# Start of a fused mLSTM and ragged-attention kernel: a packed norm tile, the first rows scaled by ScalarE, identity matmuls moved, loads reordered

**Profile.** How to read it: one execution, slowest core, us unless ns; L and a number is a source line. 1 busy time by engine, 2 the same in 40 slices (tenths; PEclk the granted TensorE clock), 3 DMA queues, 4 the chain that set the end, 5 groups by cost and what they waited for, 6 DMA issues and landing times.

```text
span 466.3 us, 9261 instructions
## 1 busy us (share of the span) xinstructions
PE 440.4 (94%) x3086; PEld 335.3 (72%) x3086; DVE 287.1 (62%) x845; ACT 293.5 (63%) x801; POOL 240.4 (52%) x402
## 2 busy tenths in 40 slices
...
GB/s 272 229 251 296 336 98 349 7 92 46 1 145 294 60 163 291 9 85 0 46 118 268 114 121 240 94 1 0 1 141 223 2 180 2 1 1 0 1 92 90
DMA packets 49619, 55.51 MB, mean 119 GB/s; under 512 B 2275, under 2 KB 35107, under 8 KB 49572
## 3 DMA queue, kind: packets, MB, share of 16 engines
...
## 4 chain that ended last, share of the span: by engine, by line
PE 80%; DVE 8%; POOL 3%; ACT 2%; issue 2%; DMA 2%; SPq 1%; DVEq 0%; ACTq 0%; POOLq 0%
PE gen L779 63%; PE attn L779 7%; PE gen L932 6%; PE gen L790 2%; DMA xn<-in_x 2%; POOL x_off L425 1%; DVE xr L606 1%; DVE um L593 1%; DVE stat L525 1%; DVE ustat L559 1%; DVE mb L552 1%; POOL u_rs L447 1%; DVE stat L612 1%; DVE xr L635 1%; DVE g_rows L544 1%
## 5 line engine op out<-in xcount | busy, mean ns | idle before, releaser
L483 POOL TENSOR_SCALAR prob<-prob,p_inv 128x256 f32<-128x256 f32 x128 | 62.8, 509 | 99.2 <-DVE p_inv L627 99.2
L622 DVE TENSOR_REDUCE neg_max<-attn 128x4 f32<-128x1024 f32 x32 | 39.0, 1219 | 61.2 <-PE attn L779 61.1
L747 ACT ACTIVATE prob<-attn,neg_max 128x256 f32<-128x256 f32 x128 | 58.9, 488 | 11.1 <-DVE neg_max L622 10.9
L779 PE MATMUL gen<-n,wk 128*128 128x256 f32 (+1 forms) x320 | 61.3, 339 | 0.0
L779 PE MATMUL gen<-wv,n 128*128 128x512 f32 x128 | 60.5, 595 | 0.0
L779 PE MATMUL gen<-vx,mb 128*128 128x129 f32 x384 | 52.8, 277 | 2.6 <-DVE mb L552 1.8
L779 PEld LDWEIGHTS gen<-n,wk 128*128 128x128 f32 x320 | 49.2, 191 | 7.5 <-issue 3.9
L779 PEld LDWEIGHTS gen<-vx,mb 128*128 128x128 f32 x384 | 48.0, 192 | 6.3 <-issue 3.9
L653 ACT ACTIVATE prob_t<-gen 128x512 f32<-128x512 f32 x64 | 37.8, 602 | 19.6 <-PE gen L932 19.2
L552 DVE SCALAR_TENSOR_TENSOR mb<-gen,mb 128x384 f32<-128x384 f32 x56 | 30.8, 553 | 28.2 <-PE gen L779 21.8
L653 ACT ACTIVATE um<-gen 128x258 f32<-128x258 f32 x64 | 24.6, 390 | 34.4 <-PE gen L779 34.0
...
## 6 DMA issues: line engine op xcount, KB each, us to landing
...
```

The source lines that it names most:

```text
L483: ins = pool.tensor_scalar(prob[:, b, s, u], prob[:, b, s, u], p_inv[:, b, j, u, i:i + 1], 1.0, ALU.mult, ALU.mult)
L622: dve.tensor_reduce(neg_max[:, b, j].rearrange("p u i -> p (u i)"), attn[n % 2][:].rearrange("p u (i k) -> p u i k", i=2), AX.X, ALU.max, ...
L747: ins = act.activation(prob[:, b, 2 * j + i, u], attn[n % 2][:, u, i * S:(i + 1) * S], ACT.Exp, bias=neg_max[:, b, j, u, i:i + 1], accum_o ...
L779: return pe.matmul(dst, lhs, rhs, start=first, stop=last, skip_group_check=True)
```

**Old kernel.**

| what | value |
|---|---|
| time, median of 3 (lowest to highest) | 468.61 us (468.57 to 468.96) |
| the profiled execution | 468.08 us, span 466.3 us |
| busy over the span | PE 440.4, ACT 293.5, DVE 287.1, POOL 240.4 us |
| 0 to 9 us | PE 0.00, DVE 6.18, ACT 1.28, POOL 5.70 us busy |
| 9 to 30 us | PE 19.51 of 21.00, DVE 10.74, ACT 8.41, POOL 9.16 us busy |
| 30 to 45 us | PE 11.57 of 15.00, DVE 12.51, DMA share 0.87 |
| 45 to 75 us | PE 25.84 of 30.00, DVE 29.37, DMA share 0.73 |
| 75 to 100 us | PE 23.94 of 25.00, DVE 14.89 |
| 100 to 240 us | PE 139.96 of 140.00 |
| 240 to 400 us | PE 159.88 of 160.00 |
| 400 to 430 us | PE 29.53 of 30.00, ACT 23.34 |
| 430 to 466 us | PE 30.20 of 36.00 |
| granted TensorE clock, every stretch | 1.00 |

**Computes.**

```python
# x, ctx: (16, 256, 512) f32
q = layernorm(x)                                  # eps 1e-5, no affine
gates = concat([q, ctx, ctx]) @ gate_kernels      # i and f gate, 4 heads
log_D = causal(cumsum(log_sigmoid(f))) + i        # (b, 4, 256, 256)
Dm = exp(log_D - rowmax(log_D))
Cm = (q_h @ k_h.T / sqrt(128)) * Dm               # k_h = v_h = ctx, per head
h  = (Cm / normalizer) @ v_h                      # then a layernorm per head
x1 = x + h
# second half: four blocks of 64 tokens; block e uses only m = 512 >> e features
for e in range(4):
    xm = layernorm(x1[:, 64*e:64*(e+1)])[..., :m]   # m = 512, 256, 128, 64
    q_e, k_e, v_e = (xm @ w[:, :m].T + b for w, b in ...)
out = x1 + project(softmax(q @ k.T * 512**-0.5) @ v)   # 8 heads of 64
```

**Modification.** It does four things. The third tile part of xn is packed: for the first 64 tokens of each batch, features 256 to 511 of both batches go to partitions 0 to 63 and 64 to 127 of one slot, so that nt transposes them with two 128-wide transposes in place of four 64-column matmuls; GpSimd makes three operations for a batch in place of two, and waits for its own in between for the second batch. For pair 0, ScalarE normalises x in place of GpSimd (new step `0.xq` of ScalarE, semaphore x0_ready). The identity matmuls are 17 ahead of the first transposes, 4 in place of 7 between them, and those before `1.gate`, `0.u` and `2.gate` are gone (7, 8 and 6); `0.warm.4` before `0.nt` and `3.warm.7` stay. Loads are issued in another order, and VectorE takes `1.scan` before `2.xs.1`.

```diff
 "tensor"
-0.xt.0.0 0.xt.0.1 0.warm.7 0.xt.1.0 0.xt.1.1 0.gate 1.xt.0.0 0.gsum 1.xt.0.1 1.xt.1.0 1.xt.1.1 1.warm.7 1.gate 0.cols 1.gsum
+0.warm.17 0.xt.0.0 0.xt.0.1 0.warm.4 0.xt.1.0 0.xt.1.1 0.gate 1.xt.0.0 0.gsum 1.xt.0.1 1.xt.1.0 1.xt.1.1 1.gate 0.cols 1.gsum
-0.sx.1.3 0.warm.8 0.u.0.0 ... 2.xt.1.1 2.warm.6 2.gate 2.gsum
+0.sx.1.3 0.u.0.0 ... 2.xt.1.1 2.gate 2.gsum
 "scalar"
-0.xt.0.0 0.xt.0.1 0.xt.1.0
+0.xq.0 0.xt.0.0 0.xq.1 0.xt.0.1 0.xt.1.0
 "vector"
-2.xs.0 1.lsg 2.xs.1 1.scan
+2.xs.0 1.lsg 1.scan 2.xs.1
 "gpsimd"
-0.xs.0 0.xq.0 0.xs.1 0.xq.1 1.xs.0 1.xq.0 1.xs.1 1.xq.1 0.sel.0 0.sel.1 2.xs.0 2.xq.0
+0.xs.0 0.xs.1 1.xs.0 1.xq.0 1.xs.1 1.xq.1 2.xs.0 2.xq.0 0.sel.0 0.sel.1
 "sync"
-0.ldkx.0 0.ldkx.1 0.ldvx.0 1.ldx.1 1.ldkx.0 2.ldx.0 1.ldkx.1 0.ldvx.1 0.ms 2.ldx.1 0.mb.0 0.mb.1 0.vecs 0.ldxr
-1.ms 2.ldkx.0 1.mb.0
+0.ldkx.0 0.ldkx.1 1.ldx.1 1.ldkx.0 1.ldkx.1 0.ldvx.0 0.ldvx.1 2.ldx.0 2.ldx.1 0.ms 0.mb.0 0.mb.1 0.vecs 0.ldxr
+1.ms 1.mb.0 2.ldkx.0
...
@@ gpsimd, xs
+                if p == 1:
+                    pool.wait_ge(x0_ready, b + 1)
@@ gpsimd, xn_step
-                for g, n in ((b * T, D), (b * T + 1, P)):
-                    ins = pool.tensor_scalar(xn[:, g, 0:n], xr[p % 2][:, g, 0:n], r12[:, 1, g:g + 1], off12[:, 1, g:g + 1], ALU.mult, ALU.add)
+                parts = ((b * T, slice(0, P), slice(0, P), slice(0, S)), (b * T + 1, slice(0, P), slice(0, P), slice(0, P)),
+                         (b * T, slice(0, TE), slice(b * TE, (b + 1) * TE), slice(S, D)))
+                for n, (g, rows, to, f) in enumerate(parts):
+                    ins = pool.tensor_scalar(xn[to, 0 if n == 2 else g, f], xr[p % 2][rows, g, f], r12[rows, 1, g:g + 1], off12[rows, 1, g:g + 1],
+                                             ALU.mult, ALU.add)
+                    if b == 1 and n == 1:
+                        own.link(ins)
                 ins.then_inc(xn_ready, 1)
+                if b == 1:
+                    pool.wait_ge(xn_ready, 2 * p + 2)
@@ scalar
+            def xq(p, b):
+                act.wait_ge(x_scaled, b + 1)
+                for g in range(b * T, (b + 1) * T):
+                    ins = add(x_of[p][:, g], x_of[p][:, g], x_off[:, g:g + 1], rstd[:, g:g + 1])
+                ins.then_inc(x0_ready, 1)
@@ tensor, xt
-                pe.wait_ge(xq_ready, 2 * p + b + 1)
+                pe.wait_ge(xq_ready if p else x0_ready, 2 * p - 1 + b if p else b + 1)
@@ tensor, gsum
+                if p == 0:
+                    pe.wait_ge(pool_consts, 2)
@@ tensor, nt
-                        for c in range(2):
-                            n = S + c * P + b * TE
-                            ins = mm(dst[:, n:n + TE], xn[:, b * T, (2 + c) * P:(3 + c) * P], ident[:, 0:TE], True, True)
+                        ins = pe.transpose(dst[:, S + b * P:S + (b + 1) * P], xn[:, 0, (2 + b) * P:(3 + b) * P], ident[:])
@@ tensor, before its list
-            pe.wait_ge(pool_consts, 2)
+            pe.wait_ge(pool_consts, 1)
```

More of the change, by code:

```diff
@@ L49 @@
     "tensor": """
[L50 to L73, removed]
+        0.warm.17 0.xt.0.0 0.xt.0.1 0.warm.4 0.xt.1.0 0.xt.1.1 0.gate 1.xt.0.0 0.gsum 1.xt.0.1 1.xt.1.0 1.xt.1.1 1.gate 0.cols 1.gsum 0.sx.0.0
@@ new lines @@
+        0.sx.0.1 0.sx.0.2 0.sx.0.3 0.sx.1.0 0.sx.1.1 0.sx.1.2 0.sx.1.3 0.u.0.0 0.u.0.1 0.u.0.2 0.u.0.3 0.u.1.0 2.xt.0.0 0.u.1.1 0.u.1.2 0.u.1.3
+        2.xt.0.1 2.xt.1.0 1.sx.0.0 1.cols 2.xt.1.1 2.gate 2.gsum 1.sx.0.1 1.u.0.0 1.sx.0.2 1.sx.0.3 1.sx.1.0 1.u.0.1 1.sx.1.1 1.sx.1.2 1.u.0.2 1.u.0.3
+        1.sx.1.3 1.u.1.0 1.u.1.1 1.u.1.2 0.warm.4 0.nt.0 0.nt.1 1.u.1.3 0.v.0 3.xt.0.0 0.k.0 0.q.0 3.xt.0.1 0.q.1 0.v.1 0.k.1 2.cols 0.v.2 0.k.2
+        0.s.0.0 2.sx.0.0 3.warm.7 3.xt.1.0 0.k.3 3.xt.1.1 0.v.3 2.sx.0.1 0.s.0.1 3.gate 0.s.1.0 1.nt.0 2.u.0.0 1.nt.1 0.s.1.1 3.gsum 0.pt.0.0 1.q.0
@@ new lines @@
+        1.k.0 1.q.1 2.sx.0.2 0.pt.0.1 1.k.1 0.pt.0.2 1.k.2 0.pt.0.3 1.s.0.0 1.k.3 0.pt.1.0 3.cols 0.pt.1.1 2.u.0.1 1.s.0.1 0.pt.1.2 2.sx.0.3 2.u.0.2
+        0.pt.1.3 0.pv.0 1.s.1.0 0.pv.1 1.s.1.1 2.sx.1.0 0.o.0 2.u.0.3 0.o.1 2.u.1.0 2.sx.1.1 1.v.0 2.sx.1.2 2.u.1.1 2.sx.1.3 1.pt.0.0 2.u.1.2 1.v.1
+        1.pt.0.1 2.u.1.3 4.xt.0.0 1.pt.0.2 4.xt.0.1 1.v.2 3.sx.0.0 1.pt.0.3 4.xt.1.0 1.pt.1.0 4.xt.1.1 1.pt.1.1 1.v.3 1.pt.1.2 4.gate 1.pv.0 1.pt.1.3
+        4.gsum 1.pv.1 3.u.0.0 3.sx.0.1 1.o.0 3.sx.0.2 1.o.1 3.u.0.1 3.sx.0.3 3.u.0.2 3.sx.1.0 3.u.0.3 3.sx.1.1 3.u.1.0 3.sx.1.2 2.nt.0 3.u.1.1
@@ new lines @@
+        3.sx.1.3 3.u.1.2 2.nt.1 3.u.1.3 2.v.0 2.q.0 2.v.1 2.k.0 2.q.1 2.s.0.0 2.k.1 2.v.2 2.k.2 5.xt.0.0 4.cols 2.k.3 5.xt.0.1 4.sx.0.0 2.v.3 2.s.0.1
+        5.xt.1.0 4.u.0.0 2.s.1.0 5.xt.1.1 3.nt.0 4.sx.0.1 3.nt.1 2.s.1.1 5.gate 3.q.0 3.k.0 2.pt.0.0 3.q.1 2.pt.0.1 3.k.1 4.u.0.1 3.k.2 2.pt.0.2
+        3.s.0.0 2.pt.0.3 3.k.3 2.pt.1.0 4.sx.0.2 5.gsum 2.pt.1.1 4.sx.0.3 2.pt.1.2 4.sx.1.0 2.pt.1.3 4.u.0.2 3.s.0.1 2.pv.0 3.s.1.0 2.pv.1 3.s.1.1
+        4.sx.1.1 2.o.0 5.cols 2.o.1 4.u.0.3 4.sx.1.2 4.u.1.0 3.pt.0.0 4.u.1.1 4.sx.1.3 3.v.0 4.u.1.2 3.pt.0.1 4.u.1.3 3.pt.0.2 6.xt.0.0 3.pt.0.3 3.v.1
@@ new lines @@
+        6.xt.0.1 3.v.2 3.pt.1.0 6.xt.1.0 3.v.3 3.pt.1.1 5.sx.0.0 3.pt.1.2 6.xt.1.1 3.pt.1.3 3.pv.0 6.gate 3.pv.1 6.gsum 5.sx.0.1 3.o.0 5.sx.0.2 3.o.1
+        5.u.0.0 4.nt.0 5.u.0.1 4.nt.1 5.sx.0.3 4.v.0 5.sx.1.0 5.u.0.2 5.sx.1.1 5.u.0.3 5.sx.1.2 5.u.1.0 4.v.1 5.sx.1.3 5.u.1.1 6.cols 5.u.1.2 7.xt.0.0
+        5.u.1.3 4.q.0 4.k.0 4.v.2 4.k.1 4.s.0.0 4.v.3 7.xt.0.1 4.q.1 7.xt.1.0 4.k.2 7.xt.1.1 4.k.3 6.sx.0.0 4.pt.0.0 4.s.0.1 7.gate 4.s.1.0 5.nt.0
+        6.sx.0.1 5.nt.1 4.s.1.1 4.pt.0.1 6.u.0.0 7.gsum 5.k.0 5.q.0 4.pt.0.2 5.q.1 6.sx.0.2 5.k.1 5.s.0.0 4.pt.0.3 6.sx.0.3 5.k.2 4.pt.1.0 5.k.3
@@ new lines @@
+        4.pt.1.1 6.u.0.1 4.pt.1.2 6.u.0.2 4.pt.1.3 5.s.0.1 4.pv.0 5.s.1.0 4.pv.1 5.s.1.1 6.sx.1.0 4.o.0 6.u.0.3 4.o.1 6.sx.1.1 6.u.1.0 5.v.0 6.sx.1.2
+        6.u.1.1 5.pt.0.0 7.cols 6.sx.1.3 5.pt.0.1 6.u.1.2 5.pt.0.2 6.u.1.3 5.v.1 5.pt.0.3 5.v.2 5.pt.1.0 5.v.3 5.pt.1.1 5.pt.1.2 7.sx.0.0 5.pt.1.3
+        5.pv.0 5.pv.1 7.sx.0.1 7.u.0.0 5.o.0 7.sx.0.2 5.o.1 7.u.0.1 7.sx.0.3 7.u.0.2 7.sx.1.0 7.u.0.3 6.nt.0 7.sx.1.1 7.u.1.0 7.sx.1.2 6.nt.1 7.u.1.1
+        7.sx.1.3 7.u.1.2 7.u.1.3 6.k.0 6.q.0 6.k.1 6.q.1 6.s.0.0 6.k.2 6.v.0 6.k.3 6.v.1 6.s.0.1 6.v.2 6.s.1.0 6.v.3 7.nt.0 7.nt.1 6.s.1.1 6.pt.0.0
@@ L74 @@
+        6.pt.0.1 7.q.0 7.k.0 6.pt.0.2 7.k.1 6.pt.0.3 7.s.0.0 6.pt.1.0 7.k.2 6.pt.1.1 7.q.1 7.k.3 6.pt.1.2 6.pv.0 7.s.0.1 6.pt.1.3 7.s.1.0 6.pv.1
+        7.s.1.1 7.pt.0.0 7.v.0 7.pt.0.1 7.v.1 7.pt.0.2 7.v.2 7.pt.0.3 6.o.0 7.pt.1.0 7.v.3 7.pt.1.1 6.o.1 7.pt.1.2 7.pt.1.3 7.pv.0 7.pv.1 7.o.0 7.o.1
     """,
     "scalar": """
-        0.xt.0.0 0.xt.0.1 0.xt.1.0 0.xt.1.1 0.gate 1.xt.0.0 0.gsum 1.xt.0.1 0.lsg 1.xt.1.0 1.xt.1.1 1.gate 0.cols 1.gsum 1.lsg 0.dec.0.0 0.dec.0.1
-        0.dec.0.2 0.dec.0.3 0.u.0.0 0.dec.1.0 0.u.0.1 0.dec.1.1 0.u.0.2 0.dec.1.2 0.u.0.3 0.dec.1.3 0.u.1.0 0.u.1.1 0.u.1.2 0.u.1.3 2.xt.0.0 1.cols
@@ L78 @@
[L78 to L97, removed]
@@ L98 @@
-        7.pt.0.1 7.pt.0.2 7.v.1 7.s.1.0 7.v.2 7.pt.0.3 7.s.1.1 7.v.3 7.pt.1.0 7.pt.1.1 7.pt.1.2 7.pt.1.3 7.pv.0 7.pv.1
+        0.xq.0 0.xt.0.0 0.xq.1 0.xt.0.1 0.xt.1.0 0.xt.1.1 0.gate 1.xt.0.0 0.gsum 1.xt.0.1 0.lsg 1.xt.1.0 1.xt.1.1 1.gate 0.cols 1.gsum 1.lsg 0.dec.0.0
+        0.dec.0.1 0.dec.0.2 0.dec.0.3 0.u.0.0 0.dec.1.0 0.u.0.1 0.dec.1.1 0.u.0.2 0.dec.1.2 0.u.0.3 0.dec.1.3 0.u.1.0 0.u.1.1 0.u.1.2 0.u.1.3 2.xt.0.0
+        1.cols 2.xt.0.1 2.xt.1.0 1.dec.0.0 1.dec.0.1 2.xt.1.1 2.gate 2.gsum 1.dec.0.2 1.dec.0.3 1.u.0.0 1.dec.1.0 2.lsg 1.dec.1.1 1.u.0.1 1.dec.1.2
@@ new lines @@
+        1.u.0.2 1.u.0.3 1.u.1.0 1.dec.1.3 1.u.1.1 1.u.1.2 0.nt.0 0.nt.1 3.xt.0.0 0.v.0 1.u.1.3 0.q.0 0.k.0 0.q.1 0.v.1 3.xt.0.1 0.v.2 0.k.1 0.k.2
+        2.cols 2.dec.0.0 0.k.3 2.dec.0.1 3.xt.1.0 3.xt.1.1 0.s.0.0 0.v.3 0.s.0.1 3.gate 1.nt.0 2.u.0.0 1.nt.1 3.gsum 0.s.1.0 0.s.1.1 1.q.0 3.lsg
+        0.pt.0.0 1.k.0 1.q.1 2.dec.0.2 2.dec.0.3 0.pt.0.1 2.dec.1.0 0.pt.0.2 1.k.1 0.pt.0.3 2.dec.1.1 1.k.2 2.dec.1.2 1.k.3 3.cols 0.pt.1.0 0.pt.1.1
+        1.s.0.0 2.u.0.1 0.pt.1.2 1.s.0.1 2.dec.1.3 0.pt.1.3 2.u.0.2 0.pv.0 3.dec.0.0 0.pv.1 1.s.1.0 1.s.1.1 2.u.0.3 2.u.1.0 3.dec.0.1 3.dec.0.2 1.v.0
@@ new lines @@
+        2.u.1.1 3.dec.0.3 2.u.1.2 1.pt.0.0 1.v.1 1.pt.0.1 2.u.1.3 3.dec.1.0 1.pt.0.2 4.xt.0.0 4.xt.0.1 1.v.2 1.pt.0.3 4.xt.1.0 1.pt.1.0 4.xt.1.1
+        1.pt.1.1 1.v.3 3.dec.1.1 4.gate 1.pt.1.2 1.pt.1.3 1.pv.0 4.gsum 1.pv.1 3.dec.1.2 3.u.0.0 4.lsg 3.dec.1.3 3.u.0.1 3.u.0.2 3.u.0.3 3.u.1.0
+        2.nt.0 3.u.1.1 3.u.1.2 2.nt.1 3.u.1.3 2.v.0 2.q.0 2.v.1 2.k.0 2.s.0.0 2.k.1 2.q.1 2.v.2 5.xt.0.0 4.cols 2.k.2 2.k.3 5.xt.0.1 4.dec.0.0
+        4.dec.0.1 4.dec.0.2 2.v.3 5.xt.1.0 4.u.0.0 2.s.0.1 5.xt.1.1 3.nt.0 3.nt.1 2.s.1.0 4.dec.0.3 5.gate 2.s.1.1 3.k.0 2.pt.0.0 4.dec.1.0 3.q.0
@@ new lines @@
+        3.q.1 4.dec.1.1 2.pt.0.1 4.dec.1.2 4.dec.1.3 3.k.1 2.pt.0.2 4.u.0.1 2.pt.0.3 3.k.2 2.pt.1.0 3.k.3 5.gsum 2.pt.1.1 2.pt.1.2 2.pt.1.3 3.s.0.0
```

(7 more changed lines are left out.)

32 lines of the change are left out of this document (18 added, 14 removed).

**Forecast.** TensorE was taken to bound 100 to 400 us, and loads, scans and identity matmuls the first 45 us. Gains of 3.9 (nt), 2.0 (start) and 1.3 us (u) sum to 7.2, so 461.4 us, range 458.0 to 465.5.

**After the run.** New time over old: 0.9857, so faster.

The changed kernel took 462.95 us (median of 4, 461.96 to 463.59) beside 468.78 us for the kernel before in the same series (median of 4, 468.57 to 469.74): ratio 0.9857, 95% interval 0.9827 to 0.9887, 5.8 us less. In a later series it took 462.07 us (median of 5) beside 469.53 us: ratio 0.9842, interval 0.9820 to 0.9866. So the gain is small, 1.4 or 1.6% of the time, and both ratios lie clear of 1.

A forecast was written before the change was run, and what follows sets the result against it.

The forecast's parts named there:

- 0.6 us less of TensorE per pair, five pairs and half of the rest, 3.9 us: In nt, eight 64-column records (0.85 us) become two transposes (0.22 us); pairs 0, 1 and 7 partly wait for others.
- GpSimd's third operation hardly matters: In the packed norm for nt, GpSimd's added operation was taken as nearly free, since GpSimd is not the limit there.
- The mask rows of pair 0 come about 2 us earlier too, because GpSimd no longer norms pair 0: At the start, pair 0's mask rows come about 2 us earlier; part of the 2 us counted for the start.
- The load lands 1.4 us earlier, and the statistic leaves the chain: At the start, pair 1's second x half lands earlier and VectorE's 1.30 us statistic leaves the chain; 2 us counted.
- Without the eight ahead of u another 1.3 us: Eight identity matmuls (2.05 us) precede um's first copy, for which ScalarE waits 1.68 us; removing them gains 1.3 us.
- The named way to a slower end: From 30 to 45 us TensorE's lower clock about doubles 11.57 us busy, ending near 473 us; slower given 0.04.

**Why the prediction was right in direction, and where its steps missed.**

Forecast were 7.2 us less: 3.9 from the packed tile, 2.0 from loads, norm and VectorE's order at the start, 1.3 from the eight identity matmuls ahead of u. Measured were 5.8 us less in the first series and 7.5 us in a later one. That the sum came near is in part luck: the packed tile gave about 1 us less than forecast and the start 1.7 us more.

**The main cause of the outcome.** The start gives most of it. With everything but the packed tile the kernel took 464.99 us beside 469.95, 5.0 us less; with the packed tile alone 467.10 us, 2.85 us less. Inside the start, it is chiefly the identity matmuls no longer standing ahead of work on the chain: with three groups of them put back (seven ahead of pair 1's gates, eight ahead of u, six ahead of pair 2's gates), the kernel lost 2.9 us again (465.00 against 462.07 in one series). The other 2 us of the start come from the loads, the norm on ScalarE, VectorE's order and the identity matmuls of pair 0's x together; no run takes these apart.

**"0.6 us less of TensorE per pair, five pairs and half of the rest, 3.9 us": the mechanism right, the size too large.** The transposes nt got 0.58 us shorter (1.11 to 0.53 us in pair 7). It counted in pairs 1 to 6, where TensorE never waits, and gave 3.3 us there. In pair 7 all was given back: TensorE waited for ScalarE's n 1.05 us in place of 0.47. Alone, the packed tile measured 2.85 us, though that kernel's stretch behind nt of pair 1 is 3.3 us shorter.

**"GpSimd's third operation hardly matters": missed.** In pair 0 it costs about 0.5 us. The timeline of GpSimd, before and then after:

```profile
59.08 2.39 POOL L469 TENSOR_SCALAR xn<-xr,r,off 128x512 f32<-128x512 f32 x4
```
```profile
55.96 3.14 POOL L473 TENSOR_SCALAR xn<-xr,r,off 128x256 f32<-128x256 f32 x6
```

That is 0.75 us more. It does not reach TensorE by GpSimd's own list, as GpSimd is idle for 5.16 us further on, until VectorE ends pair 1's statistics. It goes by VectorE, which works without a wait there. These scans of VectorE, with everything but the packed tile and then in the changed kernel, show it:

```profile
63.96 0.68 DVE L546 TENSOR_TENSOR_SCAN g_rows<-g_rows 8x256 f32<-8x256 f32 x1
64.68 0.42 DVE L548 TENSOR_TENSOR g_rows<-gz,g_rows 8x256 f32<-8x256 f32 x1
```
```profile
63.59 1.15 DVE L553 TENSOR_TENSOR_SCAN g_rows<-g_rows 8x256 f32<-8x256 f32 x1
64.77 0.81 DVE L555 TENSOR_TENSOR g_rows<-gz,g_rows 8x256 f32<-8x256 f32 x1
```

In the first, GpSimd was done with its pieces at 63.66; in the second it worked until 65.31, over both scans, and they took 0.86 us longer. VectorE had come to them 0.37 us earlier, so pair 1's statistics ended 0.48 us later, and pair 3's second x, which GpSimd norms behind them, was transposed at 84.62 in place of 84.14. TensorE, 0.39 us earlier there by pair 0's shorter nt, waited for it: so in pair 0 the packed tile gained nothing and cost 0.5 us. The kernel before has 0.68 and 0.42 us for these two, and the kernel with the packed tile alone 1.15 and 0.81 us. No run changed GpSimd's operation by itself.

**"The mask rows of pair 0 come about 2 us earlier too, because GpSimd no longer norms pair 0": earlier by 2.9 us, for other reasons.** GpSimd began to mask them at 26.25 in place of 29.14. Before, it had been idle for 10.04 us until the row maxima came back from DRAM, so its norms did not hold them up directly. The scan of pair 0, from which the maxima come, ended at 20.98 in place of 22.65. This can be followed back to the transposes of pair 0's second x. TensorE, before and then after:

```profile
10.86 2.61 PE L779 MATMUL gen<-ident 128*128 128x128 f32 x14
13.30 1.04 PE L790 MATMUL gen<-ident,x_in 128*128 128x128 f32 x8
```
```profile
1.74 6.51 PE L795 MATMUL gen<-ident 128*128 128x128 f32 x34 [1.74 <-POOL ident L405]
...
11.70 1.09 PE L806 MATMUL gen<-ident,x_in 128*128 128x128 f32 x8 [0.76 <-ACT x_in L665]
```

They came 1.60 us earlier, but that x was normalised only 0.4 us earlier (11.65 against 12.08). The rest is the identity matmuls, for which the forecast had no term: four in place of seven stand between the transposes, and seventeen run ahead of them while TensorE would only wait. The seven before took 2.61 us, where the next seven at 20.14 took 1.73, so TensorE started slowly, although the granted clock reads 1.00 in both places; that this was the lower clock is inferred from the times. The seventeen took the slow start on themselves. What is left of the 2.9 us, about 1.2 us, lies between the scan and the return of the maxima, where the loads were reordered; no run takes that apart.

**"The load lands 1.4 us earlier, and the statistic leaves the chain", 2.0 us: near in size (1.9 us at the first decayed scores, 31.83 to 29.94), wrong in its parts, so that the size is in part luck.** The transposes of pair 1's last x came 1.67 us earlier (19.24 to 17.57), as meant. But the statistic did not leave the chain: VectorE works in the order of its list, and it was only put behind the scan and still ahead of the first decayed scores, 1.30 us at 28.34. ScalarE had the first mask rows ready at 28.94, so without it those scores could have come about 1.0 us earlier (an estimate from these times). What made up for it was left out of the forecast: the seven identity matmuls ahead of pair 1's gates. Without them the copy of the gates came at 20.88 in place of 23.79, 2.9 us earlier, 1.7 us of it by the earlier x; with the three groups back, at 22.23, and the first decayed scores at 31.66, which is 0.17 us of gain and not 1.9.

**"Without the eight ahead of u another 1.3 us": the mechanism right, the size 0.7 or 1.8 us by the clock.** From the first decayed scores to the end of pair 0's statistics it was 11.19 us before (31.83 to 43.02) and 10.53 us after (29.94 to 40.47), 0.66 us of gain, since u ran at the lower clock in that execution. In an execution of a kernel that is the same up to 81 us, u took 3.68 us in place of 5.23, and the statistics ended 1.1 us sooner behind it, which makes about 1.8 us.

**The named way to a slower end, TensorE at its lower clock, came true in part.** It did not double 11.57 us of work, as the forecast's 473 us had it. It took thirty records of u from 3.6 to 5.2 us, which costs 1.1 us behind them, and ten records at 85 us from 1.91 to 3.30 us, with the transposes behind them 1.7 us on the path that sets the end. With that the profiled execution has a span only 4.5 us shorter. It does not happen each time: behind the same wait of 1.9 us these ten records took 1.91 us in two profiled executions and 3.30 and 3.45 us in two others. The spans of the changed kernel went from 459.5 us (granted clock 0.996) to 461.8 us (0.988).

The Trainium skill, "TensorE: Matmul & The Clock Gate", section "What's actually happening", says that the throttled state is the default, that activity releases it, and that the window in which the gate looks at activity runs freely and does not start anew with the kernel. The executions here fit this: behind the same wait of 1.93 or 1.94 us, and the same instructions, the granted clock was 1.00 in one and 0.50 in another. That the window's phase is what differed between them is not shown by a run.

**The profile that the forecast was read from was one of the kinder executions of before.** Its granted clock read 1.00 in every stretch and it had a span of 466.3 us; of eleven later executions of before, six had 0.995 or 0.996 and spans from 467.7 to 468.9 us. In two kernels that kept the eight identity matmuls, the profiled execution ran them at the lower clock (3.28 and 3.21 us behind waits of 2.54 and 2.96 us; 2.05 us behind 1.57 us in the profile before). So the kernel before loses to the clock too, and the difference of medians moved from 5.8 to 7.5 us between series. How the clock falls over many executions of both kernels was not measured; the two ratios, 0.9857 and 0.9842, have intervals that overlap.
